# Where the token tiles of an expert feed-forward stage are transposed: on VectorE out of four small transfers, or on TensorE out of one

## The chip, the cores and the metric

The kernel runs on one core of a Trainium2 chip. The number that counts is the device time of one execution in microseconds. TensorE (PE in the profile, its weight loads PEld), VectorE (DVE), ScalarE (ACT) and GpSimd (POOL) run their own instruction streams and meet at semaphores; SyncE (SP) issues transfers. ACT and POOL issue transfers as well, and such issues are written ACTq and POOLq.

## The reference

There are 16 sequences of 256 tokens of width 512. A gated cross-attention of mLSTM form (8 heads) comes first, then a mixture of experts, each with a residual:

```python
x = x + tanh(g_xattn) * mlstm(layernorm(x), ctx, ctx, ...)
h = layernorm(x)                       # 4096 tokens
scores = softmax(h @ router_w.T)       # 16 experts, the best 2 of each token
y = einsum(silu(h @ expert_gate[e]) * (h @ expert_up[e]), expert_down[e], gates)
s = (silu(h @ shared_gate) * (h @ shared_up)) @ shared_down
x = x + tanh(g_ffn) * (y + s)
```

An expert's inner width is 256, that of the shared part 512. All is float32.

## The kernel before, in words

**Attention stage.** The program goes through the 16 sequences. For each it computes the attention, the router, and for 12 of the 16 the shared part; it writes each normalised token row twice (once for each of its two experts) into the DRAM tensor `routed_x`, in an area per expert. At the end small tables are computed: `row_tab[n]` is the row of `routed_x` at which tile n begins, and `expert_tab[n]` its expert. A tile is 128 rows. SP writes 128 rows of zeros behind each expert's last row (`routed_x<-xn`, 16 transfers, a wait after every four), so that a tile's tail is defined.

**Expert stage.** There are always 79 tiles (`TILES`). For tile t:
- The 128 rows of 512 numbers are loaded into one of four buffers `xt[:, k, :]` (the name `x2n` in the profile, whose memory it uses). Tiles 0 to 3 are loaded by ACT, the others by SP, each as soon as the buffer's tile before has been transposed (`xt_turned`). `load_rows` (L403 to L408) makes four transfers of each load, 64 KB each: it puts 32-row groups where 32-column groups belong, so that blocks of 32 by 32 stand already in transposed places.
- `turn_rows` (L1851 to L1856), one DVE instruction, transposes every block of 32 by 32 and writes the transposed tile into PSUM bank t mod 2. It is issued three tiles ahead.
- `copy_x` on ACT (L946) rounds the bank to float32r into `xtT[:, 0]` (`x2nT` in the profile), and `rest_x` on DVE (L1860) writes what the rounding lost into `xtT[:, 1]`.
- `gate_up` on PE (L1295) makes 12 matmuls of 128x512: four chunks of the 512 inputs by three products (high by high, high by low, low by high). Gate and up lie side by side in bank 2 + t mod 2.
- `tanh_gate` on ACT (L950) and two DVE instructions (L1839, L1843) make the gated activation in `act_a` (`ctxT` in the profile).
- `turn_act` on PE (L1305) transposes it, two transposes of 128x128 into bank 4. `act_hi` on ACT (L956) and `copy_actT` on DVE (L1849) make its high and low parts (`sh_actT` in the profile).
- `down` on PE (L1314) makes 6 matmuls of 128x512. ACT copies the result out (L961) and stores it to `routed_y` (L966).

On PE these stand in a written order (`expert_step`): the first three matmuls of `gate_up(t+1)`, `turn_act(t)`, the other nine, `down(t)`. On DVE: `copy_actT(t)`, `rest_x(t+2)`, `turn_rows(t+3)`, the activation of t+1. On ACT: `act_hi(t)`, `copy_x(t+2)`, the store of t-1, `tanh_gate(t+1)`, the copy of y(t). Each engine works through its list in order, so an instruction that waits holds up all behind it. After tile 1 DVE does seven instructions for the second expert table (L1881 to L1891).

The experts' weights are loaded by POOL into one of two buffers (`area` in the profile) and split by POOL into high and low parts in a ring of two experts (`w_ring`, L669 and L672). A DMA queue brings gate and up so that partition p holds the input rows 4p to 4p+3, which is the order in which the DVE transposition leaves the inputs.

**Last stage.** PE computes the shared part of the 4 sequences left (L1350, L1358, L1369) while POOL gathers the experts' rows and DVE adds them up. Its weights come back from DRAM near the end of the expert stage (`late_lo<-kept_w`, `w_ring<-kept_w`, `late_x2nT<-kept_x`).

Of the kernel before, what the change touches and what calls it, by code (L numbers as in the profile page):

```python
# [21 lines left out]
P = 128  # L22
# [11 lines left out]
DC = D // P  # L34
# [17 lines left out]
QP = 32  # L52
NQ = P // QP
# [34 lines left out]
def flamingo_kernel(nc, x, ctx_in, g_xattn, g_ffn, igate_w, igate_b, fgate_w, fgate_b, ln_scale,  # L88
# [10 lines left out]
    with ExitStack() as stack:  # L99
# [257 lines left out]
        xt_in = [event(f"xt_in{k}", 16 * NQ) for k in range(XRING)]  # L357
# [57 lines left out]
        def _(sp):  # L415
# [85 lines left out]
        def _(pool):  # L501
# [59 lines left out]
            def load_expert(e, k):  # L561
                gu = stage[k][:, 0:DC * 2 * I].rearrange("p (c i) -> p c i", c=DC)
                dn = stage[k][:, DC * 2 * I:EW].rearrange("p (c d) -> p c d", c=IC)
                for to, of in ((gu[:, :, 0:I], expert_gate), (gu[:, :, I:2 * I], expert_up)):
                    src = of[bass.ds(e, 1)].rearrange("a (p c) i -> (a p) c i", p=P)
                    pool.dma_start(to, src).then_inc(expert_dma[k].sem, 16)
                src = expert_down[bass.ds(e, 1)].rearrange("a (c p) i -> (a p) c i", p=P)
                pool.dma_start(dn, src).then_inc(expert_dma[k].sem, 16)
# [160 lines left out]
        def _(act):  # L729
# [205 lines left out]
            for n in range(XRING):  # L935
# [33 lines left out]
            def expert_step(t, before=True, ahead2=True, ahead1=True):  # L969
                act_hi(t)  # L970
# [41 lines left out]
        def _(pe):  # L1012
# [275 lines left out]
            def gate_up(t, e, slot, of):  # L1288
                if of[0] == 0:
                    pe.wait_ge(expert_in.sem, e + 1)  # L1290
                    pe.wait_ge(xt_lo_made.sem, xt_lo_made.upto(t.n))
                    pe.wait_ge(act_made.sem, act_made.upto(t.n - 2))
                for c in of:
# [4 lines left out]
                if of[-1] == DC - 1:  # L1298
# [688 lines left out]
```

## Time and profile before

| what | value |
|---|---|
| time, median of 3 runs | 1085.82 us (1083.16 to 1087.65) |
| profiled execution, its own time | 1087.65 us |
| its span | 1085.7 us |
| PE busy | 964.2 us, 89% |
| DVE busy | 801.1 us, 74% |
| ACT busy, POOL busy | 420.6 us, 420.6 us |
| mean granted TensorE clock | 0.949 of full |
| expert stage, first gate/up matmul to the last down matmul | 617.7 us to 977.7 us |

The profile was taken in the slowest of the three runs; its span is 2 us shorter than the time measured around it. Times in the trace count from the span's start. A matmul row gives its start and how long it took to its modelled end, and matmuls overlap, so the distance between starts is what one costs.

### The profile page before, as it was taken

To read this page: it belongs to the slowest core of one execution; us is meant where nothing else is said; L and a number is where in the kernel's file an instruction comes from. 1 tells how busy PE (TensorE), PEld (TensorE's weight loads), DVE (VectorE), ACT (ScalarE), POOL (GpSimd) and SP (SyncE) were. 2 spreads that over 40 slices of the span, in tenths; PEclk is the share of its full clock that TensorE was granted. 3 is DMA by queue.
4 is the path that set the end of the run, shared out by engine and by line. 5 is a ranking of instruction groups with operands and counts; after the bars stand their busy time and mean duration, and the time that the engine had idled before them with its cause. 6 is when DMAs were issued, how large, how long until landed. Compare 5 with 4: busy or idle time off the path is not lost.

```text
span 1085.7 us, 21089 instructions
## 1 busy us (share of the span) xinstructions
PE 964.2 (89%) x6111; PEld 807.1 (74%) x6111; DVE 801.1 (74%) x1983; ACT 420.6 (39%) x949; POOL 420.6 (39%) x318
## 2 busy tenths in 40 slices
PE   3779999999999997989896389999999999899872
PEld 2669888988888886878785268888888888678661
DVE  2787889888988899888857566666666666555666
ACT  2644445444544455444512034444444444331000
POOL 4010221222022202222214607768667777006665
PEclk9989999999999999989966699999999999999886
DMA  7350201221122113121215755576567664937787
GB/s 254 109 233 2 79 32 47 88 79 39 41 79 79 40 40 117 59 98 40 79 40 210 248 191 179 183 214 201 176 204 213 184 213 140 335 133 216 265 292 261
DMA packets 94169, 155.64 MB, mean 143 GB/s; under 512 B 11088, under 2 KB 51536, under 8 KB 92144
## 3 DMA queue, kind: packets, MB, share of 16 engines
q0 software_dynamic: 18448, 69.22, 19.4%
q1 hardware_dynamic: 61408, 62.94, 17.8%
q10 hardware_dynamic: 14208, 22.16, 5.7%
q8 instruction: 57, 0.93, 0.4%
q14 instruction: 48, 0.39, 0.1%
HBM read 93.46 MB, written 60.82 MB: 142 GB/s over the span
## 4 chain that ended last, share of the span: by engine, by line
PE 69%; DVE 12%; DMA 8%; issue 7%; POOL 2%; SPq 2%; ACT 1%; DVEq 0%; POOLq 0%; ACTq 0%
PE bank L1295 18%; PE bank L1165 12%; PE bank L1314 9%; PE bank L1176 5%; PE bank L1093 4%; PE bank L1350 3%; PE bank L1028 3%; PE bank L1114 2%; PE bank L1115 2%; PE bank L1117 2%; POOL w_ring L715 2%; DMA x2n<-routed_x 2%; PE bank L1140 2%; DMA routed_x<-xn 2%; DMA base_out<-in_x_dram 2%
## 5 line engine op out<-in xcount | busy, mean ns | idle before, releaser
L1295 PE MATMUL bank<-w_ring,x2nT 128*128 x948 | 251.5, 403 | 16.1 <-POOL w_ring L655 16.1
L1295 PEld LDWEIGHTS bank<-w_ring,x2nT 128*128 128x128 f32 x948 | 173.0, 190 | 52.2 <-issue 19.1
L1165 PE MATMUL bank<-x2nT,w_ring 128*128 128x256 f32 x1152 | 148.8, 286 | 0.0
L584 POOL DMA_INDIRECT routed_x<-x2n,slot_u x64 | 65.9, 1030 | 203.9 <-DVE slot_u L1621 189.3
L1165 PEld LDWEIGHTS bank<-x2nT,w_ring 128*128 128x128 f32 x1152 | 141.4, 192 | 0.3
L1314 PE MATMUL bank<-w_ring,sh_actT 128*128 x474 | 123.5, 395 | 4.1 <-DVE sh_actT L1849 4.1
L1849 DVE TENSOR_TENSOR sh_actT<-bank,sh_actT 128x256 fp32r<-128x256 f32 x79 | 33.5, 424 | 111.0 <-ACT sh_actT L956 110.9
L669 POOL TENSOR_TENSOR w_ring<-area,one 128x3072 fp32r<-128x3072 f32 x14 | 74.3, 5305 | 89.3 <-PE bank L1314 89.3
L1314 PEld LDWEIGHTS bank<-w_ring,sh_actT 128*128 128x128 f32 x474 | 88.7, 188 | 26.2 <-issue 5.2
L672 POOL TENSOR_TENSOR w_ring<-area,w_ring 128x3072 fp32r<-128x3072 f32 x14 | 95.9, 6851 | 2.5 <-POOL w_ring L669 2.5
L1855 DVE STREAM_TRANSPOSE bank<-x2n 128x512 f32<-128x512 f32 x79 | 87.0, 1102 | 5.2 <-DMA x2n<-routed_x 5.0
L1176 PE MATMUL bank<-w_ring,sh_actT 128*128 128x512 f32 x288 | 74.9, 410 | 6.1 <-issue 6.1
L961 ACT COPY cs_in<-bank 128x512 f32<-128x512 f32 x79 | 46.4, 587 | 87.1 <-PE bank L1314 80.3
L715 POOL DMA_INDIRECT w_ring<-routed_y,y_slot x64 | 65.8, 1028 | 36.8 <-issue 15.5
L1483 DVE SCALAR_TENSOR_TENSOR area<-bank,area 128x384 f32<-128x384 f32 x128 | 65.5, 551 | 13.3 <-PE bank L1093 7.6
L591 POOL TENSOR_TENSOR x_rstd<-x_var,minus_half 128x2 f32<-128x2 f32 x16 | 12.8, 799 | 151.6 <-DVE x_var L1546 151.6
L950 ACT ACTIVATE ctxT<-bank 128x256 f32<-128x256 f32 x79 | 30.5, 386 | 99.1 <-PE bank L1295 99.1
L1176 PEld LDWEIGHTS bank<-w_ring,sh_actT 128*128 128x128 f32 x288 | 53.7, 193 | 19.8 <-issue 8.4
L1093 PE MATMUL bank<-area,ctxT 64*128 64x256 f32 (+1 forms) x512 | 67.8, 382 | 0.0
L804 ACT ACTIVATE area<-bank,key_log 128x256 f32<-128x256 f32 x128 | 61.2, 478 | 10.4 <-PE bank L1104 8.4
L1860 DVE TENSOR_TENSOR x2nT<-bank,x2nT 128x512 fp32r<-128x512 f32 x79 | 54.6, 691 | 9.6 <-ACT x2nT L946 4.5
L1114 PE MATMUL bank<-area 128*128 128x65 f32 x256 | 51.4, 284 | 10.1 <-DVE area L1483 8.0
(228 smaller groups left out, 1950.6 us busy)
## 6 DMA issues: line engine op xcount, KB each, us to landing
routed_y<-cs_in ACTq DMA_DIRECT2D x79, 256.0 KB, 3.1
x2n<-routed_x SPq DMA_DIRECT2D x300, 64.0 KB, 2.5
base_out<-in_x_dram SPq DMA_DIRECT2D x16, 512.0 KB, 5.1
cs_in<-in_ctx_dram SPq DMA_DIRECT2D x16, 512.0 KB, 4.2
area<-n_L_ffn_expert_gate_dram POOLq DMA_DIRECT2D x16, 512.0 KB, 5.1
area<-in_L_ffn_expert_up_dram POOLq DMA_DIRECT2D x16, 512.0 KB, 6.9
area<-n_L_ffn_expert_down_dram POOLq DMA_DIRECT2D x16, 512.0 KB, 8.4
out_dram<-base_out SPq DMA_DIRECT2D x32, 256.0 KB, 3.9
```

What stands on the lines that cost most here:

```text
L584: pool.indirect_dma_start(out=routed_x, in_=x2n[:, b.par, j, :], in_offset=None, out_offset=bass.IndirectOffsetOnAxis(ap=slot_u[:, b.par, ...
L669: g.tensor_tensor(w_ring[:, k, 0, :], stage[k], one[:, :].to_broadcast([P, EW]), ALU.mult).then_inc(expert_hi_in.sem, 1)
L672: g.tensor_tensor(w_ring[:, k, 1, :], stage[k], w_ring[:, k, 0, :], ALU.subtract).then_inc(expert_in.sem, 1)
L715: pool.indirect_dma_start(out=y_in[k][:, c, :], in_=routed_y, out_offset=None, in_offset=bass.IndirectOffsetOnAxis(ap=y_slot[:, at:at + 1] ...
L1093: last = mm(QK[k][:, at:at + n], ctxT[half, b.par, q, frm:frm + P], xnT[half, b.par, q, S - n:S], start=True, stop=True)
L1114: mm(HO[:, r:r + VW], cmat[:, k, 0:P], v_aug[:, b.par, 0, h, :], start=True, stop=True)
L1165: last = mm(gu_bank(b.n, m)[:, at:at + S], w[:, w_part, c, m * P:(m + 1) * P], x2nT[:, x_part, c, :], start=(c + p == 0), stop=(c == DC - ...
L1176: last = mm(FF[:, :], sh_actT[:, x_part, m, j * P:(j + 1) * P], sh_down[:, w_part, m, :], start=(m + p == 0), stop=(m == SC - 1 and p == 2))
L1295: last = mm(bank[2 + t.par][:, :], xtT[:, x_part, t.par, c * P:(c + 1) * P], w_gu[:, bass.ds(slot, 1), w_part, c, :].rearrange("p a i -> p ...
L1314: last = mm(bank[5 + t.par][:, :], act_aT[:, x_part, t.par, c * P:(c + 1) * P], w_dn[:, bass.ds(slot, 1), w_part, c, :].rearrange("p a i - ...
L1483: v.scalar_tensor_tensor(cmat[:, k, :], QK[k][:, 0:TRI], QK_SCALE, decay[:, k, :], ALU.mult, ALU.mult).then_inc(c_made.sem, 1)
L1855: v.transpose(bank[t.par][:, :].rearrange("p (c g t) -> p g c t", c=DC, t=QP), xt[:, k, :].rearrange("p (g d c) -> p g c d", c=DC, d=QP)). ...
```

## The change

The transposition of a tile's rows is done by PE: four transposes of 128x128 by the identity in place of the one DVE instruction, issued two tiles ahead, at the start of PE's step. A load is one transfer of 256 KB in place of four of 64 KB. The rounding of the transposed activation is moved from ACT to DVE. The 12 gate/up matmuls stand together, behind `turn_act`. The weights of gate and up come in the order of the other layout: partition p holds the input rows p, p+128, p+256 and p+384.

```diff
-        def load_rows(eng, row, k):
-            for q in range(NQ):
-                own = slice(q * QP, (q + 1) * QP)
-                eng.dma_start(xt[own, k, :].rearrange("t (g n) -> t g n", g=P // QP),
-                              routed_x[bass.ds(row, P), q * P:(q + 1) * P].rearrange("(g t) n -> t g n", t=QP)
-                              ).then_inc(xt_in[k].sem, 16)
...
-                load_rows(sp, row, k)
+                sp.dma_start(xt[:, k, :], routed_x[bass.ds(row, P), :]).then_inc(xt_in[k].sem, 16)
...
-                    src = of[bass.ds(e, 1)].rearrange("a (p c) i -> (a p) c i", p=P)
+                    src = of[bass.ds(e, 1)].rearrange("a (c p) i -> (a p) c i", p=P)
...
-                load_rows(act, row, n)
+                act.dma_start(xt[:, n, :], routed_x[bass.ds(row, P), :]).then_inc(xt_in[n].sem, 16)
...
             def copy_x(t):
                 act.wait_ge(xt_turned.sem, xt_turned.upto(t.n))
-                act.wait_ge(gu_made.sem, gu_made.upto(t.n - 2))
...
-            def act_hi(t):
-                act.wait_ge(act_turned.sem, act_turned.upto(t.n))
-                act.wait_ge(y_made.sem, y_made.upto(t.n - 2))
-                s.copy(act_aT[:, 0, t.par, :], bank[4][:, 0:I]).then_inc(aT_hi_made.sem, 1)
...
+            def turn_rows(n, t, k):
+
+                pe.wait_ge(xt_in[k].sem, n)
+                pe.wait_ge(xt_lo_made.sem, xt_lo_made.upto(t.n - 2))
+                for c in range(DC):
+                    last = tr(bank[t.par][:, c * P:(c + 1) * P], xt[:, k, c * P:(c + 1) * P], ident[:, :])
+                last.then_inc(xt_turned.sem, 1)
...
                 if ahead1:
                     e = expert_of(t + 1)
                     slot = pe.snap(e % RING)
-                    gate_up(t + 1, e, slot, range(0, 1))
+                if ahead2:
+                    turn_rows(lap * 16 + 16, t + 2, k)
                 turn_act(t)
                 if ahead1:
-                    gate_up(t + 1, e, slot, range(1, DC))
+                    gate_up(t + 1, e, slot)
                 down(t)
...
             def copy_actT(t):
+                dve.wait_ge(act_turned.sem, act_turned.upto(t.n))
+                dve.wait_ge(y_made.sem, y_made.upto(t.n - 2))
+                v.tensor_copy(act_aT[:, 0, t.par, :], bank[4][:, 0:I]).then_inc(aT_hi_made.sem, 1)
                 dve.wait_ge(aT_hi_made.sem, aT_hi_made.upto(t.n))
...
-            def turn_rows(t, k, lap):
-                dve.wait_ge(xt_in[k].sem, xt_in[k].upto(lap))
-                dve.wait_ge(xt_lo_made.sem, xt_lo_made.upto(t.n - 2))
-                v.transpose(bank[t.par][:, :].rearrange("p (c g t) -> p g c t", c=DC, t=QP),
-                            xt[:, k, :].rearrange("p (g d c) -> p g c d", c=DC, d=QP)).then_inc(xt_turned.sem, 1)
```

Three places show the order. The first is PE in the middle of the expert stage, one tile's step before the change: L1286 reads the tile's expert, L1295 is `gate_up`, L1305 `turn_act`, an ISA row is address arithmetic of the sequencer.

```order
L1314 MATMUL bank<-w_ring,sh_actT 128x512
L1286 TENSOR_LOAD expert_tab
L1286 ISA x2
L1290 REGISTER_ALU
L1295 ISA
L1295 MATMUL bank<-w_ring,x2nT 128x512 x2
L1295 ISA
L1295 MATMUL bank<-w_ring,x2nT 128x512
L1305 MATMUL bank<-ident,ctxT 128x128 x2
L1295 ISA
```

The same place after the change, where L1303 is `down`, L1273 the new `turn_rows`, L1294 `turn_act` and L1285 `gate_up`.

```order
L1303 MATMUL bank<-w_ring,sh_actT 128x512
L1277 TENSOR_LOAD expert_tab
L1277 ISA x2
L1273 MATMUL bank<-ident,x2n 128x128 x4
L1294 MATMUL bank<-ident,ctxT 128x128 x2
L1280 REGISTER_ALU
L1285 ISA
L1285 MATMUL bank<-w_ring,x2nT 128x512 x2
```

Between `down` of the tile before and `turn_act` there stood three matmuls of 512 columns; now four transposes of 128 columns stand there, and the three matmuls come behind `turn_act`.

The second is DVE in the same stage before the change, with the semaphores that each instruction waits for: L1849 is `copy_actT`, L1860 `rest_x`, L1855 `turn_rows`, L1839 and L1843 the activation.

```order
L1849 TENSOR_TENSOR sh_actT<-bank4,sh_actT 128x256 [waits aT_hi_made]
L1860 TENSOR_TENSOR x2nT<-bank1,x2nT 128x512 [waits xtT_made]
L1855 STREAM_TRANSPOSE bank0<-x2n 128x4x4x32 [waits xt_lo_made,xt_in2]
L1839 SCALAR_TENSOR_TENSOR ctxT<-ctxT,bank2 128x256 [waits act_tanh_made]
L1843 SCALAR_TENSOR_TENSOR ctxT<-ctxT,bank2 128x256 [waits act_silu_made]
```

After the change DVE has there, with the new rounding copy in L1847:

```order
L1847 CAST sh_actT<-bank4 128x256 [waits y_made,act_turned]
L1849 TENSOR_TENSOR sh_actT<-bank4,sh_actT 128x256 [waits aT_hi_made]
L1854 TENSOR_TENSOR x2nT<-bank1,x2nT 128x512 [waits xtT_made]
L1836 SCALAR_TENSOR_TENSOR ctxT<-ctxT,bank2 128x256 [waits act_tanh_made]
L1840 SCALAR_TENSOR_TENSOR ctxT<-ctxT,bank2 128x256 [waits act_silu_made]
```

The wait for the loaded rows (`xt_in`) has left DVE's list and stands on PE; DVE keeps five instructions in a step.

The third is ACT ahead of the expert stage before the change, where it loads the first tile: L936 and L939 read the tables, L407 issues the transfers.

```order
L936 TENSOR_LOAD expert_tab [waits scattered0,scattered1,tables_made,kept_x_out]
L936 ISA x2
L937 ISA
L939 TENSOR_LOAD row_tab [waits padded]
L939 ISA x2
L407 ISA
L407 DMA x2n<-routed_x 32x4x128
L407 ISA
L407 DMA x2n<-routed_x 32x4x128
L407 ISA
L407 DMA x2n<-routed_x 32x4x128
```

After the change:

```order
L926 TENSOR_LOAD expert_tab [waits scattered0,scattered1,tables_made,kept_x_out]
L926 ISA x2
L927 ISA
L929 TENSOR_LOAD row_tab [waits padded]
L929 ISA x2
L930 ISA
L930 DMA x2n<-routed_x 128x512
L926 TENSOR_LOAD expert_tab
```

ACT issues 4 transfers for the first four tiles instead of 16, and the reads of the tables stay. SP's list changes in the same way, one transfer for each of tiles 4 to 78.

## Rows read from the trace of the kernel before

**Rows 1.** Stretches: length, busy us of PE PEld DVE ACT POOL, PEclk, DMA share, GB/s
```profile
602.00:617.00 15.00, 0.00 (x0) 0.00 (x0) 10.49 (x5) 0.87 (x2) 11.64 (x2) 0.65 0.62 208
620.00:624.00 4.00, 4.00 (x11) 2.90 (x9) 0.35 (x1) 0.38 (x1) 1.55 (x3) 0.55 0.92 325
700.00:800.00 100.00, 100.00 (x457) 80.50 (x456) 65.89 (x115) 41.61 (x92) 71.21 (x25) 1.00 0.68 200
```

**Rows 2.** Chain of waits, 900 to 1000 us: start, us, what
```profile
901.40 0.22 PE bank L1305 x2
901.62 2.06 PE bank L1295 x9
903.68 1.40 PE bank L1314 x6
905.08 0.71 PE bank L1295 x3
...
924.41 17.92 DMA x2n<-routed_x
...
977.73 8.20 PE bank L1350 x36
985.94 0.44 PE bank L1358 x4
```

**Rows 3.** Timeline of all engines, one tile: start, us, engine, line
```profile
702.60 0.42 DVE L1843 SCALAR_TENSOR_TENSOR ctxT<-ctxT,bank 128x256 f32<-128x256 f32 x1
...
702.92 0.87 PE L1295 MATMUL bank<-w_ring,x2nT 128*128 x3
...
703.62 0.38 PE L1305 MATMUL bank<-ident,ctxT 128*128 128x128 f32 x2
```

**Rows 4.** Waits, 575 to 980 us: who waited for whom, us in total, times, longest
```profile
POOL w_ring L669 <- PE bank L1314: 89.3, 14, 29.2
```

**Rows 5.** The page's costliest groups: busy us, mean ns, idle before and its releaser
```profile
L1849 DVE TENSOR_TENSOR sh_actT<-bank,sh_actT 128x256 fp32r<-128x256 f32 x79 | 33.5, 424 | 111.0 <-ACT sh_actT L956 110.9
L1855 DVE STREAM_TRANSPOSE bank<-x2n 128x512 f32<-128x512 f32 x79 | 87.0, 1102 | 5.2 <-DMA x2n<-routed_x 5.0
```

**Rows 6.** Timeline, 600 to 642 us, start of the expert stage
```profile
602.35 7.90 DVE L1833 TENSOR_TENSOR w_ring<-area,w_ring 128x3072 fp32r<-128x3072 f32 x1
603.63 12.39 ACTq L407 DMA_DIRECT2D x2n<-routed_x  x16
...
617.71 6.41 PE L1295 MATMUL bank<-w_ring,x2nT 128*128 x15 [16.07 <-POOL w_ring L655]
...
632.70 0.86 PE L1295 MATMUL bank<-w_ring,x2nT 128*128 x3
635.69 0.44 PE L1305 MATMUL bank<-ident,ctxT 128*128 128x128 f32 x2 [2.13 <-DVE ctxT L1843]
...
639.89 1.67 PE L1314 MATMUL bank<-w_ring,sh_actT 128*128 x6 [1.71 <-DVE sh_actT L1849]
```

**Rows 7.** Chain of waits, 590 to 650 us
```profile
620.20 8.04 DMA routed_x<-xn
...
629.12 0.37 SPq L407
...
631.26 2.50 DMA x2n<-routed_x
```

**Rows 8.** Transfers by line: issues, KB each, median us from issue to landing
```profile
routed_x<-xn SPq DMA_DIRECT2D x16, 256.0 KB, 3.0
```

**Rows 9.** Timeline of PE, 580 to 584 us
```profile
580.08 1.11 PE L1028 MATMUL bank<-ident,x2n 128*128 128x128 f32 x4 [4.17 <-DVE x2n L1553]
```

**Rows 10.** Timeline of POOL, 920 to 930 us
```profile
927.56 1.59 POOL L693 DMA_DIRECT2D w_ring<-kept_w  x3 [4.41 <-PE bank L1314]
```

**Rows 11.** Timeline of PE, 929 to 947 us
```profile
929.83 1.56 PE L1314 MATMUL bank<-w_ring,sh_actT 128*128 x6
...
946.62 1.56 PE L1314 MATMUL bank<-w_ring,sh_actT 128*128 x6
```

More of the change, by code:

```diff
@@ L51 @@
 YRING = 4
-QP = 32
-NQ = P // QP
 LATE_LOADS = [9, 16]
@@ L356, in flamingo_kernel @@
         expert_in = event("expert_in")
-        xt_in = [event(f"xt_in{k}", 16 * NQ) for k in range(XRING)]
+        xt_in = [event(f"xt_in{k}", 16) for k in range(XRING)]
         xt_turned = event("xt_turned")
@@ L563, in load_expert @@
                 dn = stage[k][:, DC * 2 * I:EW].rearrange("p (c d) -> p c d", c=IC)
-                for to, of in ((gu[:, :, 0:I], expert_gate), (gu[:, :, I:2 * I], expert_up)):
-                    src = of[bass.ds(e, 1)].rearrange("a (p c) i -> (a p) c i", p=P)
+                sides = ((gu[:, :, 0:I], expert_gate, DC), (gu[:, :, I:2 * I], expert_up, DC), (dn, expert_down, IC))
+                for to, of, c in sides:
+                    src = of[bass.ds(e, 1)].rearrange("a (c p) i -> (a p) c i", p=P)
                     pool.dma_start(to, src).then_inc(expert_dma[k].sem, 16)
-                src = expert_down[bass.ds(e, 1)].rearrange("a (c p) i -> (a p) c i", p=P)
-                pool.dma_start(dn, src).then_inc(expert_dma[k].sem, 16)
             def values(b):
@@ L969, in expert_step @@
             def expert_step(t, before=True, ahead2=True, ahead1=True):
-                act_hi(t)
                 if ahead2:
@@ L1282, in _, with gate_up @@
             shared_down(Item(0, LAST), 1)
+            def turn_rows(n, t, k):
[4 more added lines that the diff above has]
+                last.then_inc(xt_turned.sem, 1)
             def expert_of(t):
                 return pe.value_load(expert_tab[0:1, bass.ds(t.n, 1)], min_val=0, max_val=E - 1)
[L1288 to L1293, printed above, removed]
+            def gate_up(t, e, slot):
+                pe.wait_ge(expert_in.sem, e + 1)
+                pe.wait_ge(xt_lo_made.sem, xt_lo_made.upto(t.n))
+                pe.wait_ge(act_made.sem, act_made.upto(t.n - 2))
+                for c in range(DC):
                     for p, (w_part, x_part) in enumerate(PARTS):
@@ L1297, in gate_up @@
                                   start=(c + p == 0), stop=(c == DC - 1 and p == 2))
-                if of[-1] == DC - 1:
-                    last.then_inc(gu_made.sem, 1)
+                last.then_inc(gu_made.sem, 1)
             def turn_act(t):
@@ L1317, in down, with expert_step @@
                 last.then_inc(y_made.sem, 1)
-            def expert_step(t, ahead1=True):
+            def expert_step(t, k, lap, ahead2=True, ahead1=True):
                 if ahead1:
@@ L1331, in _ @@
             pe.wait_ge(tables_made.sem, tables_made.upto(0))
+            turn_rows(16, Item(0, 0), 0)
+            turn_rows(16, Item(0, 1), 1)
             e = expert_of(Item(0, 0))
-            gate_up(Item(0, 0), e, pe.snap(e % RING), range(DC))
-            for n in range(TILES):
-                expert_step(Item(0, n), ahead1=n + 1 < TILES)
+            gate_up(Item(0, 0), e, pe.snap(e % RING))
+            expert_step(Item(0, 0), 2, 0)
+            expert_step(Item(0, 1), 3, 0)
+            for n in range(2, TILES - 2):
+                expert_step(Item(0, n), (n + 2) % XRING, (n + 2) // XRING)
+            for n in range(TILES - 2, TILES):
+                expert_step(Item(0, n), 0, 0, ahead2=False, ahead1=n + 1 < TILES)
             def late_gate_up(u, k):
@@ L1861, in rest_x, with expert_step @@
                                 ).then_inc(xt_lo_made.sem, 1)
-            def expert_step(t, ahead3=True, ahead2=True, ahead1=True):
+            def expert_step(t, ahead2=True, ahead1=True):
                 copy_actT(t)
@@ L1866, in expert_step @@
                     rest_x(t + 2)
-                if ahead3:
-                    turn_rows(t + 3, (t.n + 3) % XRING, (t.n + 3) // XRING)
                 if ahead1:
                     silu(t + 1)
-            turn_rows(Item(0, 0), 0, 0)
-            turn_rows(Item(0, 1), 1, 0)
             rest_x(Item(0, 0))
-            turn_rows(Item(0, 2), 2, 0)
             rest_x(Item(0, 1))
@@ L1892, in _ @@
             assert steps[0] == TABLE_STEPS + SLOT_STEPS
-            for n in range(2, TILES):
-                expert_step(Item(0, n), ahead3=n + 3 < TILES, ahead2=n + 2 < TILES, ahead1=n + 1 < TILES)
+            for n in range(2, TILES - 2):
+                expert_step(Item(0, n))
+            expert_step(Item(0, TILES - 2), ahead2=False)
+            expert_step(Item(0, TILES - 1), ahead2=False, ahead1=False)
             dve.wait_ge(base_made.sem, base_made.upto(SH[LAST]))
```

## The prediction

> **What bounds the kernel now.** I read the stretches first, because only the expert stage is changed and it must be seen alone. In its middle PE is busy for all of the 100 us at a clock of 1.00, while DVE is busy for 65.89 us and ACT for 41.61 us [rows 1]. The chain of waits comes next. In the steady state it runs on PE alone, with one pattern per tile: two transposes 0.22 us, nine matmuls 2.06, six matmuls 1.40, three matmuls 0.71, together 4.39 us [rows 2]. The 18 matmuls take 4.17 us of it, 0.232 each, and in the last stage, where the matmuls run 36 in a row, they take 8.20 / 36 = 0.228 [rows 2]. So there is no gap left in a tile: PE's own work is the period, and whatever is added to PE's list lengthens it.
>
> The timeline of one tile shows how near the nearest wait is. The activation that `turn_act` needs ends on DVE at 702.60 + 0.42 = 703.02, and PE begins the transposes at 703.62, after three matmuls that started at 702.92 [rows 3]. POOL, which splits the experts' weights, waits for PE 14 times and 89.3 us in all [rows 4], so a slower PE takes nothing from it.
>
> There are two places where the stage isn't bound by PE's own work: its start and a stretch near 935 us. Both are worked out below.
>
> **The four transposes on PE, in the steady state.** The change adds four transposes of 128x128 in float32 to each tile. The last stage has exactly this group on PE, between the same kind of matmuls: x4 in 0.44 us, and the expert stage's own x2 takes 0.22 [rows 2], so 0.11 each in both. The six that now stand together cost 0.66, and 0.44 more than before. Tiles 0 to 4 belong to the start below. Tiles 5 to 78 are 74 times 0.44 = 32.6 us. The nearest rows for other prices: if such a transpose cost only its 128 columns at a matmul's rate, it would be 0.232 / 4 = 0.058, and the sum 74 x 4 x 0.058 = 17.2. I see no row that would put it above 0.11 at a clock of 1.00. I take 0.44, the row of the same operation.
>
> The Trainium skill (TensorE: Matmul & The Clock Gate, Back-to-back issue gap) gives about 81 ns for a sustained pair of weight load and matmul at 128 columns. By it the sum would be 74 x 4 x 0.081 = 24.0 us. The trace differs, with 0.11 us for each of the transposes of rows 2; the measured one decides.
>
> The Trainium skill also has a rule that speaks for this change (VectorE: DVE Perf Modes, Rules for kernel authors): a 128x128 transpose belongs on TensorE if its result may lie in PSUM. It would hold if PE had room. In this trace DVE is the engine with a third of its time free and PE the one with none [rows 1], so here the rule's advice costs time.
>
> **Joining 3 + 9 matmuls into 12** costs or gains nothing that rows show: 0.71 + 2.06 = 2.77 for twelve, and 12 x 0.228 = 2.73 in a long row [rows 2]. I take 0, with -0.04 x 74 = -3 us as the other end.
>
> **The cover ahead of `turn_act`.** Three matmuls (0.70) go and four transposes (0.44) come, so PE reaches `turn_act` 0.26 us sooner after `down`. It now reaches it at 703.62 - 0.26 = 703.36 for an input ready at 703.02 [rows 3]. 0.34 us are left, so I take 0. If that slack isn't real, since a weight load is started ahead of its matmul, it costs up to 0.26 x 76 = 20 us.
>
> **DVE and ACT.** DVE loses the transpose of 1.10 us and gets the rounding copy. No row has that copy on DVE; the nearest is the subtraction over the same PSUM bank and shape, 0.42 us [rows 5], and the ends are nothing and twice this. All of it lies beside the 12 matmuls (2.77 us) between `turn_act` and `down`, where DVE now needs 0.42 + 0.42 us and the wait for ACT is gone. DVE's sum per tile is 65.89 / 22.8 = 2.9 us [rows 1] and becomes 2.9 - 1.10 + 0.42 = 2.2 in 4.8: no effect. ACT loses one instruction per tile and waits anyway; SP issues 75 loads instead of 300 and waits between them for `xt_turned`, as before. If the cover were gone, `down` would wait, and that would show on PE at once.
>
> **The weights' other order.** The expert loads read pieces of another length. They land while POOL waits for PE [rows 4], so I take 0. Loads that last some us longer would still be hidden; only at the start could they delay the pad rows, by a us or two either way.
>
> **The start of the stage.** Before: ACT issues 16 transfers in 12.39 us from 603.63, ends at 616.02, and only then rounds tile 0; PE's first matmul is at 617.71 [rows 6]. The row names POOL as the releaser, but ACT's list ends last. After: 12 issues go. In 12.39 us there are three table reads between the tiles; at about 0.48 us an issue (estimated from this row: 4 x 4 x 0.48 = 7.7, the rest 4.7 for the reads) ACT ends 5.8 us sooner, near 610.2. DVE is busy until 602.35 + 7.90 = 610.25 with the weights of expert 0 [rows 6], so tile 0's low part is ready near 611 and PE starts some 6.6 us earlier.
>
> That gain isn't kept, since tile 4 is next. Its load can start only when all pad rows are written, and the last pad transfer takes 8.04 us from 620.20; the load is issued at 629.12 [rows 7]. A transfer of 256 KB lands in 3.0 us [rows 8] (the last of the four small ones in 2.50, from 631.26 [rows 7]), so near 632.1. This is unchanged by an earlier PE. Before, `down(1)` ends at 632.70, 15.0 us after the first matmul [rows 6]; with two groups of four transposes more that is 611.1 + 15.0 + 0.9 = 627.0 now. From then PE stands at tile 4: a wait of some 5 us, in front of `turn_rows(4)` and with everything else of PE's list queued behind it. From 632.1 it needs 0.44 + 0.22 + 2.77 + 1.40 = 4.8 us to the end of `down(2)`, 636.9. Before, that end was at 639.89 + 1.40 = 641.3, after two waits of 2.13 and 1.71 us in which DVE stood at tile 4's rows with the activation behind them [rows 6]. So 4.4 us are gained if the clock holds. Yet a pause of 4.17 us has cost the clock elsewhere (four transposes in 1.11 us [rows 9]), and in the 15 us pause of the start it fell to half after about 4.5 us (0.65 on average [rows 1]) and came back only in the stretch 620 to 624 (0.55), some 6 us after the first matmul. If it falls in this wait, about 3 us are lost again and the gain is 1.5. I take the middle, -3.0; ends -6 (pads earlier too) and +1.
>
> **The stretch near 935 us.** A load of tile rows lands after 17.92 us [rows 2], beside what POOL fetches for the last stage (three of its loads from 927.56 [rows 10]). DVE waits, then PE. From 929.83 to 946.62 are 16.8 us for three tiles [rows 11], where 3 x 4.39 = 13.2 would do: 3.6 lost. After the change a load has four steps of 4.83 = 19.3 us to land instead of 17.5, and moves the same 256 KB in a quarter of the transfers. I take most of it as regained, -3.0; ends -3.6 and 0.
>
> **The sum.** 32.6 - 3.0 - 3.0 = +26.6 us, with the attention stage unchanged and the last stage of 108 us too (its transfers start as far ahead of the end of `down(78)` as now). The profiled execution took 1087.65 us for a span of 1085.7; it would become 1114.3. It was 1.8 above the median of 1085.82, so for the median I say 1112.5, rounded to 1113.
>
> **The rivals.**
> - *Cheaper transposes* (5 in 100). PE hides the weight loads and a transpose costs 0.058. For it: a matmul's rate. Against it: both groups of transposes in rows 2. 1085.8 + 17.2 - 6.0 = 1097.
> - *A wait at `turn_act`* (9 in 100). The shorter cover makes PE wait in every tile. For it: the slack of 0.34 us is small. Against it: PE's idle rows in the steady state are empty, even though the slack then was only 0.6. 1112.5 + 20 = 1133 at most; half of it is likelier, 1123.
> - *Not slower* (3 in 100). A matmul takes 0.232 us at the clock of 1.00; at the half clock it takes 6.41 / 15 = 0.427 [rows 6], and half of that is 0.214. If the difference comes from DVE's transposes writing PSUM beside PE, the change frees PE of it: 18 x 0.018 x 79 = 26 us, and the sum ends at 1112.5 - 26 = 1087. It decides for "not slower" from a spacing of about 0.217 downwards, and for faster only if the start gains more as well. Against it: 0.228 in the last stage, without those transposes [rows 2].
> - *Clock or start otherwise* (5 in 100): the early stage brings 10 us instead of 3, or nothing. 1105 or 1116.
>
> **How the numbers follow.** The forecast has 78 in 100, with its own range from 1106 (joined matmuls -3, start -6, some of it) to 1119 (start +1, stall kept +3, run to run 2 us). To the wait's likelier half and towards the cheap transposes the range is widened to 1102 to 1122. About half a per cent, 5.4 us, is what this kernel's measurement can tell from none. Faster 0.02, no change 0.03, slower 0.95.
>
> **What would show it right or wrong.** Right: in the steady state x6 transposes in 0.66 us and a period near 4.83 us, PE busy throughout, DVE near 46 us in 100; ACT's last issue near 610, PE's first gate/up matmul near 611, a wait for tile 4's rows ending near 632; no wait near 935. Wrong: PE idle before `turn_act` with DVE as releaser (the rival's wait), matmuls spaced under 0.22 us, the six transposes in clearly less than 0.6, or a load of tile rows that PE waits for in the middle of the stage.

## The result, and where the time went

The changed kernel takes 1118.71 us in the median (1115.02 to 1120.71) against 1085.78 for the kernel before: the ratio is 1.0305, with a 95% interval from 1.0277 to 1.0332. It is slower, by 33 us. The forecast was 1113, in a range from 1102 to 1122.

Read the stretch in the middle of the expert stage first. The columns are those of [rows 1], whose row for 700 to 800 us answers to this one:

```profile
700.00:800.00 100.00, 100.00 (x498) 82.54 (x497) 47.40 (x104) 30.31 (x62) 64.81 (x22) 1.00 0.56 186
```

PE is busy throughout, as before. DVE has fallen from 65.89 to 47.40 us and ACT from 41.61 to 30.31. Two engines that had room were relieved, and the one that had none got the work. The timeline of one tile shows the new period (start, us, engine, line; it answers to [rows 2, 3]):

```profile
699.74 0.42 DVE L1840 SCALAR_TENSOR_TENSOR ctxT<-ctxT,bank 128x256 f32<-128x256 f32 x1
...
700.50 0.38 PE L1294 MATMUL bank<-ident,ctxT 128*128 128x128 f32 x2
...
704.91 0.60 PE L1273 MATMUL bank<-ident,x2n 128*128 128x128 f32 x4
...
705.34 0.38 PE L1294 MATMUL bank<-ident,ctxT 128*128 128x128 f32 x2
...
705.48 3.02 PE L1285 MATMUL bank<-w_ring,x2nT 128*128 x12
...
708.35 1.56 PE L1303 MATMUL bank<-w_ring,sh_actT 128*128 x6
...
709.75 0.60 PE L1273 MATMUL bank<-ident,x2n 128*128 128x128 f32 x4
```

From 704.91 to 709.75 is 4.84 us, against 4.39. The four new transposes take 0.43 (704.91 to 705.34). The activation is ready at 700.16 and PE takes it at 700.50: the slack of 0.34 us is the one worked out ahead.

To see which stage grew, I take three marks: the small transposes that make the tables, the first matmul of the last stage, and the end of the span. The timeline of PE before and after:

```profile
596.96 0.27 PE L1280 MATMUL bank<-ident,tile_info 128*1 128x128 f32 x1
...
977.57 0.63 PE L1350 MATMUL bank<-w_ring,late_x2nT 128*128 128x512 f32 x2
```

```profile
603.84 0.27 PE L1263 MATMUL bank<-ident,tile_info 128*1 128x128 f32 x1
...
1013.03 0.63 PE L1347 MATMUL bank<-w_ring,late_x2nT 128*128 128x512 f32 x2
```

| stretch, us | before | after | difference |
|---|---|---|---|
| span's start to the tables | 597.0 | 603.8 | +6.9 |
| tables to the last stage ("expert stretch") | 380.6 | 409.2 | +28.6 |
| last stage to the span's end | 108.1 | 108.1 | 0.0 |
| span | 1085.7 | 1121.1 | +35.4 |

The change was made in the second row's stretch. That splits once more, at the end of `down` of tile 2, which is the start of the work behind it: 641.39 before, 646.84 after. The start of the stage is 1.4 us shorter (44.4 and 43.0 us from the tables), and from there on it is 30.0 us longer (336.2 and 366.2).

The start after the change, in the timeline, answers to [rows 6]:

```profile
610.62 7.50 ACTq L930 DMA_DIRECT2D x2n<-routed_x  x4
613.85 1.09 PE L1273 MATMUL bank<-ident,x2n 128*128 128x128 f32 x4 [5.33 <-issue]
...
619.74 4.80 PE L1285 MATMUL bank<-w_ring,x2nT 128*128 x12 [1.77 <-DVE x2nT L1854]
...
640.35 0.86 PE L1273 MATMUL bank<-ident,x2n 128*128 128x128 f32 x4 [4.77 <-DMA x2n<-routed_x]
...
641.29 4.31 PE L1285 MATMUL bank<-w_ring,x2nT 128*128 x12
645.44 1.56 PE L1303 MATMUL bank<-w_ring,sh_actT 128*128 x6
```

ACT's issues take 7.50 us instead of 12.39. PE's first gate/up matmul comes 15.9 us after the tables, before it was 20.8. Then PE stands 4.77 us at tile 4's rows, as forecast, and the clock falls in that wait: twelve matmuls take 4.15 us from start to start (641.29 to 645.44), against 2.87 in the steady state (705.48 to 708.35). The chain of waits shows why tile 4 is late, the same two steps as in [rows 7]:

```profile
627.63 8.91 DMA routed_x<-xn
636.70 0.28 SPq L464
637.42 2.89 DMA x2n<-routed_x
```

The first row of the table is not what the change was made for. Of what runs ahead of the tables only the loads of the gate and up weights of experts 0 and 1 differ, in the order in which they read; POOL issues them at 579.39 us before and at 586.28 after, when the 6.9 us are already there. Up to 397 us the two traces agree within 0.2 us. Then the granted clock parts them. Stretches of 5 us, columns as in [rows 1], before:

```profile
415.00:420.00 5.00, 4.27 (x37) 3.60 (x35) 4.69 (x10) 3.38 (x10) 2.31 (x3) 0.96 0.58 195
420.00:425.00 5.00, 4.11 (x40) 3.66 (x44) 4.62 (x17) 2.46 (x7) 0.30 (x1) 1.00 0.72 285
```

and after:

```profile
415.00:420.00 5.00, 5.00 (x29) 4.70 (x28) 3.71 (x9) 3.10 (x9) 2.51 (x4) 0.50 0.60 181
420.00:425.00 5.00, 4.28 (x24) 3.30 (x22) 3.41 (x10) 1.37 (x3) 0.00 (x0) 0.50 0.76 294
```

PE has short pauses there, and the clock stays at half for longer in one trace than in the other. Whether the program has any part in this isn't shown. So a whole span can differ by several us without a difference in the stage that was changed, and the experiments below are read by their expert stretch first and by their time second.

### The profile page after: what moved, and what is told of

The parts are those of the page before. It is cut to its first block, busy times and chain, and to the rows that moved or that the text cites. A ratio compares the mean times of both kernels' runs of the same rounds, so it can differ in the third digit from the quotient of the medians.

```text
span 1121.1 us, 20851 instructions
## 1 busy us (share of the span) xinstructions
PE 1008.5 (90%) x6427; PEld 850.0 (76%) x6427; DVE 757.2 (68%) x1983; ACT 391.6 (35%) x870; POOL 421.5 (38%) x318
## 3 DMA queue, kind: packets, MB, share of 16 engines
q0 software_dynamic: 18448, 69.22, 18.3%
## 4 chain that ended last, share of the span: by engine, by line
PE 74%; DVE 10%; issue 7%; DMA 4%; POOL 2%; SPq 1%; ACT 1%; POOLq 0%; DVEq 0%; ACTq 0%
PE bank L1285 19%; PE bank L1148 12%; PE bank L1303 10%; PE bank L1159 4%; PE bank L1011 4%; PE bank L1076 4%; PE bank L1347 3%; PE bank L1273 3%; PE bank L1097 2%; PE bank L1100 2%; PE bank L1098 2%; POOL w_ring L705 2%; PE bank L1123 2%; DMA routed_x<-xn 2%; PE bank L1294 2%
## 5 line engine op out<-in xcount | busy, mean ns | idle before, releaser
L1285 PE MATMUL bank<-w_ring,x2nT 128*128 x948 | 242.0, 404 | 1.8 <-DVE x2nT L1854 1.8
L1285 PEld LDWEIGHTS bank<-w_ring,x2nT 128*128 128x128 f32 x948 | 174.5, 191 | 38.0 <-issue 2.6
L1836 DVE SCALAR_TENSOR_TENSOR ctxT<-ctxT,bank 128x256 f32<-128x256 f32 x79 | 33.3, 422 | 141.0 <-ACT ctxT L939 141.0
L1303 PE MATMUL bank<-w_ring,sh_actT 128*128 x474 | 123.7, 396 | 1.1 <-DVE sh_actT L1849 1.1
L1303 PEld LDWEIGHTS bank<-w_ring,sh_actT 128*128 128x128 f32 x474 | 88.9, 188 | 22.5 <-issue 1.4
L939 ACT ACTIVATE ctxT<-bank 128x256 f32<-128x256 f32 x79 | 30.5, 386 | 192.5 <-PE bank L1285 192.5
L1847 DVE CAST sh_actT<-bank 128x256 fp32r<-128x256 f32 x79 | 33.6, 425 | 61.6 <-PE bank L1294 61.6
L1076 PEld LDWEIGHTS bank<-area,ctxT 64*128 64x128 f32 x512 | 51.9, 209 | 11.6 <-issue 5.5
```

What stands on the lines that cost most here:

```text
L1076: last = mm(QK[k][:, at:at + n], ctxT[half, b.par, q, frm:frm + P], xnT[half, b.par, q, S - n:S], start=True, stop=True)
L1285: last = mm(bank[2 + t.par][:, :], xtT[:, x_part, t.par, c * P:(c + 1) * P], w_gu[:, bass.ds(slot, 1), w_part, c, :].rearrange("p a i -> p ...
L1303: last = mm(bank[5 + t.par][:, :], act_aT[:, x_part, t.par, c * P:(c + 1) * P], w_dn[:, bass.ds(slot, 1), w_part, c, :].rearrange("p a i - ...
```

## The experiments

Each kernel was timed beside the kernel before. In these sessions that kernel stood at 1089 to 1093 us, so only ratios carry over. That also throws light on the result: its 1085.78 us stands on four runs (1083.16 to 1087.65), while the 66 later ones of the same kernel have a median of 1091.2. The changed kernel's 21 runs on record have one of 1118.7. By these it is 27.5 us slower, a ratio of 1.025, below the 95% interval of the first comparison. They were not all measured side by side, so this is weaker than a ratio of one session, but it is what the expert stretch (28.6 us) and three of the kernels below, whose expert stretch is within 2 us of the changed one's, say as well (1.0218 to 1.0257).

| run | ratio to before (95%) | expert stretch, us | period of a tile, us |
|---|---|---|---|
| before | 1 | 380.6 | 4.39 |
| changed | 1.0305 (1.0277 to 1.0332) | 409.2 | 4.84 |
| changed, one transpose of four | 1.0198 (1.0141 to 1.0256) | 405.2 | 4.78 |
| changed, transposes twice | 1.0546 (1.0491 to 1.0602) | 440.7 | 5.24 |
| before, matmuls joined | 1.0307 (1.0254 to 1.0360) | 408.9 | 4.76 |
| before, rounding on DVE | 0.9993 (0.9965 to 1.0021) | 381.3 | 4.39 |
| changed, matmuls 3 + 9 | 1.0242 (1.0179 to 1.0304) | 410.9 | 4.84 |
| changed, 3 + 9, one transpose | 1.0023 (0.9989 to 1.0057) | 384.4 | 4.50 |
| changed, four transfers | 1.0218 (1.0152 to 1.0284) | 410.0 | 4.84 |
| changed, weights in the old order | 1.0257 (1.0197 to 1.0318) | 409.9 | 4.84 |
| changed, expert loads held | 1.0205 (1.0162 to 1.0249) | 404.9 | 4.84 |
| before, expert loads held | 0.9994 (0.9962 to 1.0027) | 379.3 | 4.39 |
| before, held, ACT interleaved | 1.0010 (0.9985 to 1.0035) | 379.9 | 4.39 |
| before, held longer, interleaved | 0.9959 (0.9927 to 0.9992) | 375.3 | 4.39 |

**One transpose of four.**

```diff
-                for c in range(DC):
+                for c in range(1):
                     last = tr(bank[t.par][:, c * P:(c + 1) * P], xt[:, k, c * P:(c + 1) * P], ident[:, :])
```

> The changed kernel with one of the four transposes of a tile; three chunks of the tile are left out, and the matmuls read old numbers there. Theory (the transposes lie open on PE, 0.11 us each): a tile takes 4.84 - 0.33 = 4.51 us and the expert stage is 79 x 0.33 = 26 us shorter than in the changed kernel, near 1092 in all. Rival (most of the added time comes from another part of the change, such as the order of PE's list or the single transfers): less than 12 us shorter.

The expert stretch is 4.0 us shorter, not 26. The theory as it was put fell, and the rival's number came out. The timeline of PE and the waits of PE's weight loads (us in total, times, longest) say why:

```profile
705.22 0.27 PE L1273 MATMUL bank<-ident,x2n 128*128 128x128 f32 x1
705.37 0.44 PE L1294 MATMUL bank<-ident,ctxT 128*128 128x128 f32 x2
705.72 3.04 PE L1285 MATMUL bank<-w_ring,x2nT 128*128 x12
```

```profile
PEld bank L1294 <- DVE ctxT L1840: 18.3, 76, 0.4
```

In each of 76 tiles PE now waits for the activation. The two transposes of the activation take 0.35 us instead of 0.14, and their weight load now starts with them (PEld at 705.36) and no longer 0.10 us ahead (705.24, against 705.34, in the changed kernel).

**The transposes twice.**

```diff
-                for c in range(DC):
+                for c in list(range(DC)) * 2:
```

> The changed kernel with each of the four transposes made twice. Theory (0.11 us each, open): a tile takes 4.84 + 0.44 = 5.28 us, 79 x 0.44 = 35 us more than the changed kernel, near 1153. Rival (a transpose at a matmul's rate, 0.058): 18 us more. Rival (the clock falls with so many transposes): over 50 us more, and a granted clock under 1.00 in the middle of the expert stage.

The stretch is 31.5 us longer than the changed kernel's, or 79 x 0.40. It lies near the first theory (35), far from 18 and from 50; by it a transpose costs 0.10 us. Two starts of the new transposes and a stretch:

```profile
704.28 1.03 PE L1273 MATMUL bank<-ident,x2n 128*128 128x128 f32 x8
...
709.52 1.03 PE L1273 MATMUL bank<-ident,x2n 128*128 128x128 f32 x8
```

```profile
700.00:800.00 100.00, 100.00 (x537) 84.58 (x536) 43.62 (x96) 29.95 (x58) 60.93 (x24) 1.00 0.51 170
```

The clock stays at 1.00 in this stretch, with ten transposes beside the 18 matmuls of a tile.

**The matmuls joined, in the kernel before.**

```diff
-                    gate_up(t + 1, e, slot, range(0, 1))
                 turn_act(t)
                 if ahead1:
-                    gate_up(t + 1, e, slot, range(1, DC))
+                    gate_up(t + 1, e, slot, range(DC))
```

> The kernel before with the 12 gate/up matmuls of a tile together, behind the transposes of the activation, and nothing else changed. Theory (three matmuls of cover are needed, four transposes are enough): without any cover PE reaches the transposes at 702.92 for an input ready at 703.02 plus some 0.06, so PE waits 0.15 to 0.3 us in each tile: 11 to 23 us slower than before. Rival (the cover isn't needed): no difference.

The stretch grows by 28.3 us, more than the 11 to 23 expected, and as much as the whole change adds to it. No work was added. Timeline and waits:

```profile
703.20 1.56 PE L1314 MATMUL bank<-w_ring,sh_actT 128*128 x6
...
704.28 0.42 DVE L1842 SCALAR_TENSOR_TENSOR ctxT<-ctxT,bank 128x256 f32<-128x256 f32 x1
704.75 0.20 PEld L1305 LDWEIGHTS bank<-ident,ctxT 128*128 128x128 f32 x2 [0.42 <-DVE ctxT L1842]
704.75 0.44 PE L1305 MATMUL bank<-ident,ctxT 128*128 128x128 f32 x2
```

```profile
PEld bank L1305 <- DVE ctxT L1842: 34.8, 76, 2.2
```

`down` ends at 703.20 + 1.40 = 704.60, so PE itself waits only 0.15 us for the input. The rest of the 0.37 us a tile is that the next matmuls follow the transposes' start 0.36 instead of 0.14 us later. What goes with it is the weight load of the transposes: here it starts together with them, at 704.75, while in the kernel before it started 0.23 us ahead of them (PEld's timeline, against 703.62 in [rows 3]):

```profile
703.39 0.37 PEld L1305 LDWEIGHTS bank<-ident,ctxT 128*128 128x128 f32 x2
```

Here a wait costs more than its own length.

This run also has a stall near 960 us, at a period of 4.76 us and with the old four transfers (chain of waits, then PE's timeline):

```profile
945.28 1.11 DVE bank L1854
...
948.98 18.32 DMA x2n<-routed_x
```

```profile
957.55 0.44 PE L1305 MATMUL bank<-ident,ctxT 128*128 128x128 f32 x2
...
975.58 0.44 PE L1305 MATMUL bank<-ident,ctxT 128*128 128x128 f32 x2
```

From 957.55 to 975.58 three tiles take 18.0 us, where 3 x 4.76 = 14.3 would do. The buffer is free at 945.28 + 1.11 = 946.39 and its new rows are there at 948.98 + 18.32 = 967.30, 20.9 us later, which four steps of 4.76 (19.0) don't cover.

**The rounding on DVE, in the kernel before.** `act_hi` is taken from ACT, and the copy stands at the head of `copy_actT`:

```diff
-                act_hi(t)
...
+                dve.wait_ge(act_turned.sem, act_turned.upto(t.n))
+                dve.wait_ge(y_made.sem, y_made.upto(t.n - 2))
+                v.tensor_copy(act_aT[:, 0, t.par, :], bank[4][:, 0:I]).then_inc(aT_hi_made.sem, 1)
```

> The kernel before with the rounding of the transposed activation on DVE in place of ACT, and nothing else changed. Theory (hidden): DVE has 2.9 + 0.42 = 3.3 us of work in 4.39, its activation of the next tile begins 0.3 us later and is still 0.3 us ahead of PE: no difference within 3 us. Rival (DVE's list with its transpose is then too long ahead of the activation): PE waits for DVE in each tile, 8 to 25 us slower.

No difference: 381.3 against 380.6 us. This part of the change is hidden.

**Both orders of the matmuls, with four transposes and with one.** In the changed kernel three gate/up matmuls stand again behind the new transposes and ahead of `turn_act`:

```diff
                     turn_rows(lap * 16 + 16, t + 2, k)
+                if ahead1:
+                    gate_up(t + 1, e, slot, range(0, 1))
                 turn_act(t)
                 if ahead1:
-                    gate_up(t + 1, e, slot)
+                    gate_up(t + 1, e, slot, range(1, DC))
```

> The changed kernel with the first three gate/up matmuls ahead of the activation's transposes again, behind the four new ones; all work is done. Theory (in the changed kernel the four transposes are cover enough, PE's list is the bound): a tile keeps 4.84 us, no difference within 3 us. Rival (the joined list costs something in the changed kernel, a few exposed weight loads): 0.1 us a tile, 8 us faster.

> The same with one of the four new transposes; three chunks of a tile are left out and the matmuls read old numbers there. Theory (the run with one transpose and the joined list saved only 4 us in the expert stage because PE then waited for the activation; with the three matmuls as cover the transposes' own price shows): a tile takes 4.84 - 0.33 = 4.51 us and the expert stage is 25 us shorter than in the split kernel with four. Rival (three transposes are worth only 0.05 us a tile, whatever covers them): 4 us shorter.

With four transposes the order is nothing: 410.9 and 409.2 us. With one transpose and the three matmuls as cover the stretch is 384.4, so three transposes are now worth 26.5 us, as the theory said (25), where under the joined order they were worth 4. PE's timeline of a tile with one transpose:

```profile
703.93 0.27 PE L1273 MATMUL bank<-ident,x2n 128*128 128x128 f32 x1
703.96 0.94 PE L1286 MATMUL bank<-w_ring,x2nT 128*128 x3
704.74 0.38 PE L1296 MATMUL bank<-ident,ctxT 128*128 128x128 f32 x2
...
708.43 0.27 PE L1273 MATMUL bank<-ident,x2n 128*128 128x128 f32 x1
```

4.50 us from 703.93 to 708.43, with no wait. These four runs together settle the steady state. PE's list has a place, between `down` and the activation's transposes, in which there must be enough work: 0.11 us of it (one transpose) is too little, 0.43 is enough, and nothing in between was tried. In the kernel before three matmuls fill it, work that is due anyway. In the changed kernel the new transposes fill it, and the matmuls only moved behind. What is added is the transposes' own 0.43 us either way, but whoever takes them out of the changed kernel without moving the matmuls back gets almost none of it.

**Four transfers for a tile, in the changed kernel.**

```diff
-                sp.dma_start(xt[:, k, :], routed_x[bass.ds(row, P), :]).then_inc(xt_in[k].sem, 16)
+                for q in range(DC):
+                    sp.dma_start(xt[:, k, q * P:(q + 1) * P], routed_x[bass.ds(row, P), q * P:(q + 1) * P]).then_inc(xt_in[k].sem, 16)
```

> The changed kernel with each tile's load made in four transfers of 64 KB again, 512 bytes of each row at a time. Theory (the single transfer ends the stall near 935 us and starts the stage sooner): ACT issues for some 12 us, PE's first gate/up matmul is 5 us later, which the wait for tile 4 swallows; a load again takes over 15 us beside the weights of the last stage and PE waits 2 to 4 us there; 2 to 5 us slower in all. Rival (the number of transfers is nothing to the stage, the longer period alone ended the stall): no wait there and no difference.

The theory's first half held: PE's first gate/up matmul comes 21.7 us after the tables instead of 15.9, the wait for tile 4's rows is gone, and `down` of tile 2 ends 43.8 us after them instead of 43.0. So that the changed kernel starts sooner is worth 0.8 us at most. The second half fell. The slowest load between 900 and 990 us took this long from issue to landing, first in this kernel, then in the changed one:

```profile
DMA to landing us min/median/max: 1.7/2.2/13.6
```

```profile
DMA to landing us min/median/max: 2.5/3.8/9.0
```

Before it was 17.92 us [rows 2]. 13.6 us still fit into the four steps of 4.84 us that a load has, PE waits for nothing there, and the stretch is 410.0 against 409.2. The single transfer lands sooner, but four transfers don't bring the stall back. Nor is it the period alone: the kernel before with its matmuls joined has nearly this period (4.76) and the old form of the four transfers, and it kept its stall of 3.8 us; by its 20.9 us from the free buffer to the rows, four steps of 4.84 us (19.4) wouldn't have been enough either. The two forms move the same 64 KB each. Each transfer of the old form writes 32 of the 128 partitions, each of this one all 128; why the one lands after 18.3 us at most and the other after 13.6 is open.

**The weights in the old order, in the changed kernel.** For gate and up the pattern of the load is the old one again:

```diff
-                    src = of[bass.ds(e, 1)].rearrange("a (c p) i -> (a p) c i", p=P)
+                    order = "a (p c) i -> (a p) c i" if c == DC else "a (c p) i -> (a p) c i"
+                    src = of[bass.ds(e, 1)].rearrange(order, p=P)
```

> The changed kernel with gate and up weights loaded in the order of the kernel before (four rows in a row for each partition), so that the inputs' chunks meet the wrong weights: the numbers differ, the work doesn't. Theory (the expert loads are hidden in either order): no difference, the median landing of a gate load within 1 us. Rival (pieces of another length slow the loads and the pad rows beside them): the last pad transfer lands over 2 us earlier or later.

409.9 against 409.2 us. The gate loads land in 4.4 us (issues, KB each, median us to landing), in the changed kernel in 4.6, and the last pad transfer in 9.22 against 8.91:

```profile
area<-n_L_ffn_expert_gate_dram POOLq DMA_DIRECT2D x16, 512.0 KB, 4.4
```

```profile
area<-n_L_ffn_expert_gate_dram POOLq DMA_DIRECT2D x16, 512.0 KB, 4.6
```

The order is hidden. As its work is that of the changed kernel, this run is also a second measurement of the change: 1.0257, which is 28 us of 1092.

**The expert loads held back.** In both kernels POOL waits for the pads ahead of the loads of experts 2 and 3:

```diff
-            load_expert(2, 0)
-            pool.wait_ge(expert_in.sem, expert_in.upto(1))
-            load_expert(3, 1)
             pool.wait_ge(tables_made.sem, tables_made.upto(0))
+            pool.wait_ge(padded.sem, padded.upto(E - 1))
+            load_expert(2, 0)
+            pool.wait_ge(expert_in.sem, expert_in.upto(1))
+            load_expert(3, 1)
```

> The changed kernel, in which POOL starts the loads of experts 2 and 3 only when all pad rows are written. Theory (tile 4's rows are late because the last pad transfer lands beside those loads): the last pad lands in about 3 us instead of 8.9, tile 4 some 5 us earlier, PE's wait for it of 4.8 us goes, the expert stage is 4 to 6 us shorter. Rival (the pads' issue alone sets it): no difference.

> The kernel before with the same one edit. Theory: the last pad lands in about 3 us instead of 8.0 and DVE no longer stands at tile 4's rows, so the two waits of PE, 3.8 us together, go: 3 to 5 us faster than before. Rival: no difference, since the rows of tile 4 then land beside the expert loads instead.

In the changed kernel it works: PE takes tile 4 at 633.83 without a wait, and the stretch is 4.3 us shorter (PE's timeline):

```profile
632.42 1.56 PE L1304 MATMUL bank<-w_ring,sh_actT 128*128 x6
633.83 0.60 PE L1274 MATMUL bank<-ident,x2n 128*128 128x128 f32 x4
```

In its place PE now waits 1.2 us in front of `down` of tile 2, which is explained below.

In the kernel before the same edit gives 1.3 us of the stretch, and the time shows no difference. The chain of waits there:

```profile
621.69 2.01 DMA routed_x<-xn
...
629.77 11.54 DMA x2n<-routed_x
```

The last pad does land in 2.01 us. But now a tile's rows land beside the expert loads, 11.54 us after their issue; the rival was right. PE has three waits there, of 1.17, 1.69 and 0.97 us. The first and the last come from tile rows. The middle one doesn't, and it stands in the kernel before too, as the 1.71 us at 639.89 in [rows 6]. Its chain of waits shows what DVE does there:

```profile
635.63 0.10 DVE shift L1881
...
639.25 0.44 DVE sh_actT L1849
```

Those are the seven instructions for the second expert table, 3.6 us between the activation and `copy_actT`. So of the "3.8 us together" of the expectation 1.7 were never the rows' and couldn't go. In the changed kernel the seven instructions lie inside PE's wait for tile 4; where that wait is gone, 1.2 us of them come out.

**ACT interleaved, and the loads held longer.** ACT loads tiles 0 and 1, and tiles 2 and 3 between its roundings; POOL waits for the pads in the first run, for tile 4's transposition in the second.

```diff
             copy_x(Item(0, 0))
+            load_first(2)
             copy_x(Item(0, 1))
+            load_first(3)
...
+            pool.wait_ge(xt_turned.sem, xt_turned.upto(4))
             load_expert(2, 0)
```

> The kernel before with that edit and one more: ACT loads tiles 0 and 1, rounds tile 0, loads tile 2, rounds tile 1, loads tile 3. Theory (PE's first gate/up matmul waits for ACT, which issues 16 transfers ahead of its first rounding): the first matmul comes some 4 us earlier and, with tile 4 no longer late, this is kept: 6 to 9 us faster than before. Rival (the weights of expert 0, split by DVE until 610.25, or tile 3's later load take it back): as b_hold.

> The kernel before with ACT's loads and roundings interleaved as in the run with both edits, and POOL's loads of experts 2 and 3 only after tile 4 is transposed. Theory (with the pads alone protected, the four small transfers of tile 4 landed beside the expert loads after 8.7 to 11.5 us and took the gain back): now they land in about 3 us, PE has no wait over 1 us between its first gate/up matmul and 650 us, and the expert stage is 6 to 9 us shorter than before, in all 4 to 9 us faster. Rival (tiles 5 to 8 are loaded late instead, the wait only moves): no difference, with DVE waiting for another tile's rows.

The first run gives nothing (1.0010): PE's first gate/up matmul comes 4.6 us earlier, as expected, but a tile's rows land after 8.74 us, and PE waits 6.2 us at once. In the second the stretch is 5.3 us shorter than before and the ratio is 0.9959 (0.9927 to 0.9992): faster than both kernels, by 0.4%, and by less than expected. The expected stretch without a wait over 1 us doesn't appear: PE waits 1.15 us for tile 4's rows, 1.72 for the table instructions, and 0.64 because a later tile's rows land beside the loads (chain of waits, then PE's timeline):

```profile
620.17 2.60 DMA routed_x<-xn
...
634.35 10.34 DMA x2n<-routed_x
```

```profile
634.79 1.66 PE L1320 MATMUL bank<-w_ring,sh_actT 128*128 x6 [1.72 <-DVE sh_actT L1855]
```

## The prediction against the runs

- **PE's list is the period, and what is added to it is added to the time.** Held. The period grew by 0.45 us and PE is busy throughout.
- **Four transposes cost 0.44 us, 74 tiles 32.6 us.** Held within the term: 0.45 x 74 = 33.3, and doubling them gave 0.40 a tile. By the 81 ns of the Trainium skill (TensorE: Matmul & The Clock Gate, Back-to-back issue gap) it would have been 24.0.
- **Joining the matmuls costs 0.** In the changed kernel yes (409.2 and 410.9). As a statement on the edit by itself it is wrong: in the kernel before it costs 28.3 us. The sum came out because the two edits cover each other, which the prediction saw as a rival with a ceiling of 20 us; that ceiling was too low, since it counted the wait (0.26) and not what came on top of a wait (0.22).
- **The slack at `turn_act` is 0.34 us and holds.** Held, 700.16 to 700.50. One transpose instead of four is already too little.
- **The rounding, the weights' order and the number of SP's issues cost nothing.** Held in a run each: 381.3 against 380.6, 409.9 and 410.0 against 409.2.
- **The start brings 3.0 us.** It brought 1.4, so this term was too large by 1.6. The mechanism was as told, down to the wait at tile 4 (4.77 us) and the clock that falls in it; the middle was a hedge. That the end with the fallen clock (1.5) came out is in part luck. ACT's issues became 4.9 us shorter and not 5.8, PE started 4.9 earlier and not 6.6. Tile 4's rows came 1.3 us later than forecast (36.5 us after the tables, 35.1 forecast), since the last pad took 8.91 us, and the clock cost some 1.7 instead of 3. The reading of the start before was wrong in one point as well: the wait of 1.71 us was DVE's table work and not tile 4's rows. It did no harm, as that work is inside PE's wait after the change.
- **The stall near 935 us gives 3.0 us back.** It gave 3.3, as the difference 33.3 - 30.0, near the 3.6 lost before [rows 11], and no tile's rows are waited for there. Four transfers in another form end the stall too, so the single one isn't needed for it; the longer period doesn't do it by itself, as the joined kernel shows.
- **The sum of the stage.** +26.6 forecast, 33.3 - 3.3 - 1.4 = +28.6 measured.
- **No cheaper matmuls.** The rival by which DVE's transposes slow the matmuls fell: the 18 matmuls of a tile take 4.39 - 0.14 = 4.25 us before (the nine start at 703.76, 0.14 us after the transposes) and 709.75 - 705.48 = 4.27 after.
- **The attention stage is unchanged.** In the profiled pair this step failed: the stage has the same instructions but for the order of two experts' loads, and took 6.9 us more. Over the traces of this case the tables come at 594.1 to 599.5 us in the six kernels with the old expert stage, 597.7 in the mean, and at 595.4 to 606.9 us in the eight with the new one, 601.4 in the mean. By and large they come later where the granted clock up to them is lower (0.95 at 594.1, 0.91 at 606.9), but that isn't all of it (603.8 and 606.5 both at 0.93). Whether 3.7 us belong to the changed program or all of it is chance is open.
- **From 1113 to 1118.7.** 2.0 us of it are the expert stretch. The rest, nearly 4 us, isn't in the stages that the prediction worked out: the forecast was set on the 1085.8 us of the first runs, and later runs of the same kernel had a median of 1091.2. That 1118.7 lies even within the forecast's own range, which ended at 1119, is in part luck: that end stood for a start that brings nothing and a stall that stays, and neither happened. The second measurement of the same work, at 1.0257, fits the 28.6 us of the expert stretch without anything from the attention stage.

## What to carry to other kernels

Before work is moved between engines, look at the stretch in which it runs: an engine that is busy for 100 of 100 us pays for each instruction that is added, and what the relieved engines win was worth nothing here. Price the order of the list too: ahead of an instruction that waits for another engine there must stand enough work to cover the wait and to prepare what follows, and removing work from that place can gain next to nothing (4 us here, where the work removed was worth 26). When a transfer that is waited for lands late beside a large one, delaying the large one until the next transfers are through helped here (5.3 us of the stretch), and delaying it for the first alone did not (0.7). What remains is to be read wait by wait: one of the waits there came from another engine's work.

## What the runs showed that was not expected

- A wait of 0.15 us in front of two short transposes cost 0.37 us a tile; their weight load, which ran 0.23 us ahead of them before, started with them.
- Beside the loads of the last stage the slowest part of a load of 256 KB landed 17.9 us after its issue in the old form of four parts (18.3 with the matmuls joined), 13.6 us in another form of four parts, and 9.0 us as one transfer.
- 1.7 us of PE's waits at the start of the stage were DVE's seven table instructions, and stayed when the loads were held back.
- The code ahead of the expert stage, alike but for the order in which two experts' weights are read, took from 594 to 607 us. In the pair compared the granted clock is at half for different lengths of time from about 410 us on.
